# Second normalised half in another PSUM bank: a two-layer attention and mixture-of-experts kernel

## The edit

"n" 1 uses bank 1 for every batch but the last, where it stays in bank 0. A helper, `bank_no`, now gives the bank to both the code that addresses it and the code that waits for it.

```diff
@@ TRIPS
-        8: ("o", -1, 3, 0, 1), 9: ("k", 2, 1, 0, 0), 11: ("n", -1, 0, 0, 1), 12: ("k", 2, 1, 1, 0), 13: ("n", -1, 1, 0, 0),
+        8: ("o", -1, 3, 0, 1), 9: ("k", 2, 1, 0, 0), 11: ("n", -1, 0, 0, 1), 12: ("k", 2, 1, 1, 0), 13: ("n", -1, 1, 0, 1),
@@ attention
-            if b == 0 and kind in ("q", "v"):
-                return work[t]
-            return work[BANK[kind, t]]
+            return work[bank_no(kind, t, b)]
+
+        def bank_no(kind, t, b):
+            if kind in ("q", "v") and b == 0:
+                return t
+            return 0 if kind == "n" and t == 1 and b == B - 1 else BANK[kind, t]
@@ bank_free
-                bank = t if kind in ("q", "v") and b == 0 else BANK[kind, t]
+                bank = bank_no(kind, t, b)
```

## What the kernel has to compute

```python
x = x + jnp.tanh(g_xattn[0]) * _L0_xattn_ref(_layernorm(x), ctx_1024, ctx_1024, mask_BxS2_ff0, Wq, bq, Wk, bk, Wv, bv, Wp, bp)
x = x + jnp.tanh(g_ffn[0]) * _L0_ffn_ref(_layernorm(x), gate_weight, gate_up_proj, down_proj)
x = x + jnp.tanh(g_xattn[1]) * _L1_xattn_ref(_layernorm(x), ctx_1024, ctx_1024, mask_Bx1xS_if1, Wq, bq, Wk, bk, Wv, bv, Wo, bo)
x = x + jnp.tanh(g_ffn[1]) * _L1_ffn_ref(_layernorm(x), wg, w1, b1, w2, b2)

# inside each attention, x of shape (8, 512, 256), 16 heads of 16:
scores = jnp.einsum('bhqd,bhkd->bhqk', wq, wk) / jnp.sqrt(jnp.asarray(Dh, wq.dtype))
att = jax.nn.softmax(scores, axis=-1)
out = jnp.einsum('bhqk,bhkd->bhqd', att, wv)
return out.transpose(0, 2, 1, 3).reshape(B, S, H * Dh) @ Wp + bp
```

## The kernel as it stood

| | |
|---|---|
| median of three runs | 1949.95 us |
| profiled execution, its own time | 1950.42 us |
| its span in the trace | 1948.7 us |
| TensorE (PE) matmul busy | 1758.9 us, 90% |
| VectorE (DVE) busy | 1031.1 us, 53% |
| ScalarE (ACT) busy | 886.9 us, 46% |
| GpSimd (POOL) busy | 783.7 us, 40% |

### Profiler output for the unedited kernel

The page is one execution under the profiler, slowest core; times in us unless marked ns, Lnnn a source line. Parts: engine busy times, 40 slices in busy tenths (PEclk is TensorE's granted clock), DMA queues, the critical chain, the costliest instruction groups (busy, mean ns, idle before and its releaser), DMA issues. The chain is left out here.

```text
span 1948.7 us, 30766 instructions
## 1 busy us (share of the span) xinstructions
PE 1758.9 (90%) x10589; PEld 1063.5 (55%) x10597; DVE 1031.1 (53%) x3214; ACT 886.9 (46%) x1684; POOL 783.7 (40%) x772
## 2 busy tenths in 40 slices
PE   7799999998848999588999999999967999999997
PEld 5455555555537888443344444433334766666675
DVE  5767767778366544257777777677421122112211
ACT  4466666655503232146777778666731111111110
POOL 4221666765615778432114224211133234433323
PEclk9899999999969999899999999999988999999999
DMA  5566455553218888453233343241133123333314
GB/s 162 169 186 186 133 158 142 168 161 98 80 42 194 174 176 180 86 173 120 77 114 110 92 129 118 70 125 47 66 95 94 31 68 87 87 80 83 75 29 134
DMA packets 210331, 224.06 MB, mean 115 GB/s; under 512 B 40048, under 2 KB 200818, under 8 KB 209511
## 3 DMA queue, kind: packets, MB, share of 16 engines
q1 hardware_dynamic: 176394, 177.49, 30.3%
q0 software_dynamic: 33408, 44.69, 11.9%
q10 hardware_dynamic: 384, 0.05, 0.0%
HBM read 156.14 MB, written 87.06 MB: 125 GB/s over the span
## 5 line engine op out<-in xcount | busy, mean ns | idle before, releaser
L851 ACT ACTIVATE pt<-stb 128x512 f32<-128x512 f32 x832 | 473.3, 600 | 239.8 <-PE stb L761 123.5
L1018 DVE TENSOR_REDUCE nmx<-mxb 128x1 f32<-128x512 f32 x494 | 327.2, 685 | 123.7 <-PE mxb L744 122.2
L761 PE MATMUL stb<-qst,kst 99*128 99x512 bf16 (+4 forms) x1024 | 328.2, 344 | 2.8 <-ACT pt L851 2.4
L744 PE MATMUL mxb<-kst,qst 96*128 96x512 bf16 (+2 forms) x986 | 309.5, 346 | 22.7 <-DVE nmx L1018 9.5
L1015 DVE CUSTOM_DVE_ANT_0 mxb<-mxb,hide_max 128x256 f32<-128x256 f32 (+2 forms) x492 | 231.3, 516 | 109.2 <-PE mxb L744 104.6
L777 PE MATMUL ob<-pt,va 128*32 128x512 f32 (+3 forms) x2048 | 220.9, 526 | 2.5 <-ACT pt L851 1.7
L761 PEld LDWEIGHTS stb<-qst,kst 102*128 102x128 bf16 (+1 forms) x1024 | 99.9, 99 | 204.8 <-ACT pt L851 126.1
L1387 POOL DMA_INDIRECT slots<-number,place x192 | 187.8, 978 | 58.7 <-issue 58.4
L1357 POOL TENSOR_TENSOR qk<-qk,parts 128x512 f32<-128x512 f32 x60 | 68.4, 1163 | 309.7 <-ACT qk L890 204.6
L1935 POOL DMA_INDIRECT x_after_l<-e_y,e_token x56 | 87.2, 1557 | 243.0 <-DVE e_y L1900 229.5
L744 PEld LDWEIGHTS mxb<-kst,qst 99*128 99x128 bf16 (+1 forms) x986 | 88.8, 99 | 131.1 <-DVE nmx L1018 45.1
(11 more groups left out here) (279 smaller groups left out, 2988.7 us busy)
## 6 DMA issues: line engine op xcount, KB each, us to landing
kst<-qk_parts SPq DMA_DIRECT2D x384, 64.0 KB, 2.3
qst<-qk_parts SPq DMA_DIRECT2D x384, 64.0 KB, 2.3
qk_parts<-parts SPq DMA_DIRECT2D x14, 1536.0 KB, 6.6
rows<-rows SPq DMA_DIRECT2D x15, 1060.0 KB
crow<-in_ctx SPq DMA_DIRECT2D x16, 512.0 KB, 5.0
x_after_l<-xres SPq DMA_DIRECT2D x16, 512.0 KB, 3.3
e_gu_nat<-in_L_ffn_gate_up_proj SPq DMA_DIRECT2D x64, 128.0 KB
qst<-in_L_ffn_w SPq DMA_DIRECT2D x8, 1024.0 KB, 6.5
```

Source lines behind the costliest of these rows:

```text
L744: last = pe.matmul(out, qst[par][0:rows_used, h, qt * P:(qt + 1) * P], kst[par][0:rows_used, h, 0:nk], start=True, stop=True)
L761: last = pe.matmul(bank[:, to:to + S - q_from(kt)], kst[par][0:ROWS, h, kt * P:(kt + 1) * P], qst[par][0:ROWS, h, q_from(kt):S], start=Tru ...
L851: act.activation(pt[:, slot(b, u), q0:S], stb[no % N_ST][:, q0:S], ACT.Exp, scale=SCALE).then_inc(s["st_free"], 1)
L1018: last = dve.tensor_reduce(nmx[:, qt, h:h + 1], got[:, at:at + k_to(qt)], AX.X, ALU.max, negate=True)
```

## Measured

The edit hardly moved the run time (-0.31%).

The change makes the kernel faster by 0.31%: the ratio to the kernel before is 0.9969, 95% interval 0.9961 to 0.9978. The medians are 1945.33 us (16 runs, 1939.26 to 1949.71) and 1951.73 us for the kernel before, timed beside it (16 runs, 1945.97 to 1956.75). On 1951.73 us this ratio is a gain of 6.1 us, with the interval 4.3 to 7.6 us; the two medians by themselves lie 6.4 us apart.

The account below looks back on a forecast made before the run. The prediction took TensorE, running matmuls in fixed order, to set the pace where the change acts. Its terms, 4.0 + 1.8 - 0.5 - 1.0 = 4.3 us gained, gave 1945.6 us, range 1942.3 to 1949.8.

Parts of the forecast that it names:

- Ten stalls, five batches in each layer, all removed: TensorE's waits for key evacuation before the second normalised half: 8.6 us in ten waits, which the change takes away.
- Second layer, 0.8 us for each of five stalls, 4.0 us: TensorE can start the second half 0.92 us earlier; with VectorE's row maxima holding it a little, 0.8 us times five batches.
- First layer, only 0.35 us of each stall, since ScalarE's copy of the half is next, 1.8 us: Of each 0.80 us stall, only ScalarE's 0.26 us idle and some overlap can be won: about 0.35 us, times five.
- Batches 5 and 6, which have no key projection, lose 0.5 us in four places, two in each layer: These batches lose a free bank and gain a wait on the first half's copy: 0.5 us in all.
- 1 us taken back by later waits: About 1 us of the rest of the gain was expected to be lost to later waits.
- The strongest way to a slower kernel: Earlier TensorE work gains nothing; bank 1 waits cost 0.6 us each in batches 5 and 6, both layers: near 1952.3 us.

## Afterwards

### Why the prediction was right, and where steps of it missed

The main cause is one wait. In each iteration TensorE transposes the normalised attention outputs in two halves, ScalarE copies each out of its PSUM bank, and the output projection uses both copies. Before the change, the second half shared PSUM bank 0 with the second half of a later batch's key projection, and TensorE, which runs its matmuls in order, stood until ScalarE had copied (evacuated) those keys: ten times, for 0.80 us in the first layer and 0.92 us in the second. In the other bank the half waits only for ScalarE's copy of the first half, which in these ten places is done before TensorE gets there: in the second layer it ends at 1178.89 us and the second half starts at 1179.82 us. With the new bank kept and the wait for the keys put back, the kernel took 1952.84 us, 1.0007 of the kernel before (0.9996 to 1.0017); with the change it took 1945.33 us, 0.9969 (0.9961 to 0.9978). So the gain is that wait, as far as the intervals can tell, and the bank by itself gives none.

In the stalled places no later matmul was run ahead: after the matmul of 1185.10 us none starts until the half at 1186.40 us. The Trainium skill, TensorE: Matmul & The Clock Gate, section Step-by-step: what each phase is for, states that matmuls stay in program order and only weight loads are pulled ahead of them; the trace agrees. The Trainium skill, PSUM — Partial Sum Buffer, section PSUM bank collisions raise a hardware error, states that two engines on one bank and quadrant (32 partitions) at once collide, and that PSUM is to be guarded by bank and quadrant, or simply by bank, and not by address; no run here shows it.

The forecast was 1945.6 us, a gain of 4.3 us, and the measured gain was 6.1 us (4.3 to 7.6). That the time itself, 1945.33 us, came within 0.3 us of the forecast is luck: the forecast started from 1949.95 us, the median of three runs, and the kernel before later measured 1951.73 us; this 1.8 us and the 1.8 us by which the gain was counted too small cancel. The mechanism was right, and three terms of the sum were off. Point by point:

- *Ten stalls, five batches in each layer, all removed.* Right: 8.6 us of such waits before, and none after.
- *Second layer, 0.8 us for each of five stalls, 4.0 us.* Right in kind, mis-sized. TensorE is busy 69.4 of 70.1 us in an iteration there, and each iteration became 1.14 us shorter (71.25 to 70.11), 5.7 us in five. Two things were wrong in the size. The recorded idle time of 0.92 us was taken as the whole stall, but the stall was longer: from the start of the matmul ahead (1185.10) to the start of the half (1186.40) it is 1.30 us, where without a stall the half starts 0.22 us after that matmul (both rows stand below the list), so 1.08 us were lost, and the half's transposes took 0.66 instead of 0.60 us, which makes 1.14 us. And 0.12 us was deducted for VectorE holding TensorE, which did not happen: the projection starts the full 1.14 us earlier. With the change in the second layer alone the kernel was 5.3 us faster (3.1 to 7.4).
- *First layer, only 0.35 us of each stall, since ScalarE's copy of the half is next, 1.8 us.* Right: the projection starts 0.37 us earlier in each of five batches, and the wait before it grew from 0.22 to 0.87 us. ScalarE's chain of keys, exponential and copy had only 0.26 us of idle time to give, and 0.12 us more by the copy's overlap with the exponential: it starts 0.48 us after it, though the exponential is recorded with 0.60 us. With the change in the first layer alone the kernel measured 1948.98 us, 0.9991 (0.9981 to 1.0001), which agrees with this sum but is too rough to confirm it; the timelines do.
- *Batches 5 and 6, which have no key projection, lose 0.5 us in four places, two in each layer.* Right in kind, 0.3 us too small: the projection comes 0.17, 0.34, 0.03 and 0.25 us later, 0.8 us. With bank 0 kept for these two batches the starts went back to their old places.
- *1 us taken back by later waits.* Wrong: nothing was, as far as the traces show. Iterations at the full granted clock are shorter by the full 1.14 and 0.38 us.
- *The strongest way to a slower kernel: everything given back, and 0.6 us for each new wait.* Neither held; the dearest of the four places, batch 6 of the first layer, came 0.34 us later.

The matmul ahead of the half in the second layer, before the change and after it (start us, us, engine, line, operation):

```profile
1185.10 0.38 PE L744 MATMUL mxb<-kst,qst 96*128 96x512 bf16 x1
```

```profile
1179.60 0.38 PE L747 MATMUL mxb<-kst,qst 96*128 96x512 bf16 x1
1179.82 0.60 PE L681 MATMUL work<-ident,on 128*128 128x128 f32 x4
```

The two misses, the stall read too short and the give-back that never came, have the same sign: 5.7 us came where 4.0 us were counted, and 1 us was deducted for nothing. The costs in batches 5 and 6 were 0.3 us more than counted. Put together, 4.3 + 1.7 + 1.0 - 0.3 = 6.7 us, which agrees with the measured gain.

### What to carry to other kernels

When one engine runs its queue in order and is nearly full, look at which consumer must finish before each shared buffer is written again, and pair a write with a buffer whose consumer finished long ago; here moving one write to the other of two banks removed ten stalls and added no work. Look also at the places that had no stall: in four of them the new bank made the projection 0.8 us later in all, and keeping the old bank there took this back in the timelines. Size a removed stall by the start-to-start distance around it against an unstalled place, not by the idle time alone. Then follow the result to its next user: where another engine's chain is next in line, as in the first layer, only that chain's own idle time can be won.

### What the runs showed of the hardware

A stall on TensorE costs more than the idle time in its row. A matmul of 512 columns is recorded with 0.38 us, but in a full queue the next one starts 0.22 us after it, so before a stall 0.16 us is counted as busy in which the next matmul would already have been running: 0.92 + 0.16 = 1.08 us lost. The Trainium skill, TensorE: Matmul & The Clock Gate, in its sections Single matmul latency and Back-to-back issue gap, gives formulas by which a warm 512-column bf16 matmul takes an estimated (398 + 512) / 2.4 = 379 ns alone, and 512 / 2.4 + 2.5 = 216 ns from one start to the next as the isolated gap. The starts in the trace, 0.22 us apart, agree with the second; the recorded 0.38 us agrees with the first, but the ends of matmuls are modelled in this profile, so it is no test of it.

A wait on its own after another wait was slightly dearer: with the keys' wait added behind the bank's, the gap was 1.01 us where the single wait had 0.92 us, and the projection came 0.06 us later (in the first layer 0.89 and 0.80 us, and 0.07 us). Why was not tried.

The scatter between runs is partly the granted clock. Below are stretches of the same work, in pairs, the second of each pair at a mean granted clock below 1.00. The columns are: stretch; its length; busy us and count of instructions of TensorE, its weight loads, VectorE, ScalarE and GpSimd; granted clock as a share of full speed; DMA share; GB/s. The kernel before, first layer:

```profile
323.11:384.42 61.31, 56.90 (x461) 34.06 (x459) 43.37 (x199) 41.18 (x77) 43.38 (x47) 1.00 0.49 143
```

```profile
199.02:261.83 62.81, 58.51 (x460) 34.38 (x459) 44.21 (x202) 41.21 (x77) 44.24 (x47) 0.97 0.56 157
```

The second layer's iteration of batch 5, with the change in the first layer alone and then with the new bank and the keys' wait put back:

```profile
1316.96:1379.56 62.60, 59.42 (x361) 22.86 (x360) 50.45 (x128) 41.82 (x80) 9.37 (x11) 1.00 0.10 36
```

```profile
1324.42:1391.41 66.99, 64.00 (x361) 23.52 (x360) 50.65 (x127) 42.03 (x80) 9.37 (x11) 0.92 0.10 34
```

The lower clock, for part of the stretch 1.2 instead of 2.4 GHz, cost 1.5 us in one and 4.4 us in the other. In the second, the granted clock was 0.50 from 1360 to 1368 us; before it fell TensorE had been busy 15.4 of the 16 us from 1340 to 1356 us, and 3.8 of the next 4 us. The dips lay in different iterations in different runs. The largest is most of a gain like this one, so spans of single runs can't judge the change; iterations at 1.00 in both traces can.

Such a dip can also pass for an effect of the change. The iteration that starts with batch 6 of the first layer took 37.81 us before (granted clock 1.00) and 39.53 us after (0.96), 1.72 us more. But with the first layer left as before and only the second changed, it took 39.14 us, also at 0.96: some 1.3 us of the difference is the clock, and 0.39 us the new bank, near the 0.34 us read from the starts.
